# Combining the rows of eight experts per token: a chain on VectorE, or ScalarE, GpSimd and VectorE in turn

**Profile.** One profiled execution on the slowest core, in us unless ns is written; L12 is line 12 of the kernel. 1 busy time (PEld: TensorE's weight loads), 2 busy tenths in 40 slices (PEclk: granted clock), 3 DMA queues, 4 the chain that ended last, 5 costly groups with the idle time before them and its releaser, 6 DMA issues. The chain is left out here.

```text
span 2300.1 us, 43203 instructions
## 1 busy us (share of the span) xinstructions
PE 1939.4 (84%) x17023; PEld 1252.2 (54%) x17023; DVE 1805.8 (79%) x2804; ACT 1202.0 (52%) x1546; POOL 1015.8 (44%) x883
## 2 busy tenths in 40 slices
PE   3499999998999999899689997757989999886777
PEld 3267777776677777777455554432235555432323
DVE  6489999999999999999387776677865655567882
ACT  4577666666666666666234342501445555453345
POOL 2456666666666667664210001617750000036650
PEclk9799999999999999999899998956999999999898
DMA  4399998999999999999830000217126545523230
GB/s 131 99 169 173 175 171 159 172 162 169 166 166 164 172 159 173 168 169 168 201 149 0 0 0 19 83 54 188 43 56 140 144 121 129 146 59 93 85 90 31
DMA packets 750407, 282.68 MB, mean 123 GB/s; under 512 B 683234, under 2 KB 738582, under 8 KB 748554
## 3 DMA queue, kind: packets, MB, share of 16 engines
q1 hardware_dynamic: 737930, 254.89, 56.3%
q0 software_dynamic: 12288, 25.21, 3.8%
HBM read 82.64 MB, written 46.33 MB: 56 GB/s over the span
## 5 line engine op out<-in xcount | busy, mean ns | idle before, releaser
L708 DVE TENSOR_TENSOR a_rows<-a_probs,a_rows 128x1024 f16<-128x1024 f32 x272 | 526.9, 1975 | 5.5 <-ACT a_rows L755 4.9
L1605 DVE TENSOR_REDUCE s_pmax<-s_MX 128x1 f32<-128x512 f32 (+3 forms) x640 | 365.4, 606 | 179.6 <-PE s_MX L1389 85.8
L747 ACT ACTIVATE a_probs<-a_S,a_negmax 128x1024 f32<-128x1024 f32 (+7 forms) x384 | 316.6, 862 | 323.8 <-DVE a_negmax L693 168.6
L1535 ACT ACTIVATE s_PT<-s_ST 128x1024 f32<-128x1024 f32 (+3 forms) x320 | 278.7, 895 | 363.0 <-PE s_ST L1408 202.1
L625 PE MATMUL a_S<-k_part,acc 128*128 128x512 f16 (+3 forms) x1920 | 386.9, 350 | 11.5 <-ACT a_probs L747 6.0
L644 PE MATMUL a_O<-v_part,x 128*128 128x129 f16 x4368 | 280.3, 226 | 44.4 <-DVE a_out L702 33.0
L1386 PE MATMUL s_MX<-s_ks,s_qs 102*128 102x512 bf16 (+3 forms) x640 | 227.3, 375 | 98.9 <-DVE s_pmax L1605 77.9
L1282 POOL DMA_INDIRECT xT<-ye,take x128 | 131.0, 1023 | 405.6 <-DMA ye<-s_res 322.5
L644 PEld LDWEIGHTS a_O<-v_part,x 128*128 128x128 f16 x4368 | 268.9, 101 | 54.3 <-DVE a_out L702 40.3
L691 DVE TENSOR_REDUCE a_piecemax<-a_S 128x1 f32<-128x1024 f32 (+7 forms) x256 | 252.4, 986 | 42.8 <-PE a_S L625 31.1
L755 ACT CAST a_rows<-a_probs 128x1024 f16<-128x1024 f32 x272 | 271.8, 1048 | 18.1 <-DMA x<-a_rows 11.1
(11 more groups left out here) (205 smaller groups left out, 3195.2 us busy)
## 6 DMA issues: line engine op xcount, KB each, us to landing
xe<-zeros SPq DMA_DIRECT2D x8, 1024.0 KB, 16.8
s_rows<-xe SPq DMA_DIRECT2D x32, 256.0 KB, 3.1
ye<-s_res SPq DMA_DIRECT2D x32, 256.0 KB, 2.2
s_qs<-qd SPq DMA_DIRECT2D x96, 64.0 KB
s_wg<-in_gate SPq DMA_DIRECT2D x32, 192.0 KB, 3.3
s_wu<-in_up SPq DMA_DIRECT2D x32, 192.0 KB, 3.8
s_wd<-in_down SPq DMA_DIRECT2D x32, 192.0 KB, 4.2
s_ks<-kd SPq DMA_DIRECT2D x18, 256.0 KB, 9.2
```

Source lines behind the costliest of these rows:

```text
L708: v.tensor_tensor(rows[:, n % NR, HALF:], probs[:, n % NP, :], rows[:, n % NR, 0:HALF], ALU.subtract).then_inc(s["rows_low"], 1)
L747: ins = act.activation(probs[:, n % NP, here], S[USE["piece", n] % NS][:, here], ACT.Exp, bias=negmax[:, u % 4, e:e + 1])
L1535: act.activation(PT[:, u % 2, 2 * pr:2 * pr + 2, q0:CH], ST[pr][:, :, q0:CH], ACT.Exp).then_inc(s["exp_done"], 1)
L1605: ins = v.tensor_reduce(pmax[:, j % 2, hd, tt, r:r + 1], MX[n % 2][:, 0:w], AX.X, ALU.max)
```

**Timings so far.**

| | us |
|---|---|
| median of 3 runs (2302.45 to 2309.74) | 2305.47 |
| profiled execution, its own time | 2301.88 |
| span of the profile | 2300.1 |
| PE busy over the span | 1939.4 (84%) |
| DVE busy over the span | 1805.8 (79%) |
| ACT busy over the span | 1202.0 (52%) |
| POOL busy over the span | 1015.8 (44%) |
| stretch 2050 to 2100: PE, DVE, ACT, POOL busy of 50 | 33.79, 38.46, 21.67, 27.59 |
| stretch 2150 to 2200: PE, DVE, ACT, POOL busy of 50 | 37.39, 41.71, 17.89, 27.67 |
| stretch 2000 to 2050: PE, DVE, ACT, POOL busy of 50 | 45.96, 32.41, 26.86, 12.49 |

**Task.**

```python
logits = xf @ router_weight
topw, topi = top_k(softmax(logits), 8)
topw = topw / topw.sum(-1)
# each expert takes at most CAP = 128 tokens, in order
h = silu(xe @ gate_proj) * (xe @ up_proj)       # by expert
ye = h @ down_proj                              # [64, 128, 256]
contrib = where(valid, ye[se, pos], 0) * flat_w
out = zeros.at[tok].add(contrib)                # a token's eight rows, weighed and summed
x = x + attention(xn) * silu(out)               # second layer
```

**Modification.** A tile's eight rows are weighed in place by ScalarE, four in each of two units that follow each other. GpSimd then adds rows 4 to 7 onto rows 0 to 3 in one instruction, after it has issued the fetches of the next tile. VectorE does the last two halvings, two instructions three units after the first weighing. The tiles come every 3 1/3 units, from unit 103 on, where they came every 2 2/3 units from 104 on. The fetched rows have three buffers; the third lies in the place of the expert weights. Two semaphores of the setup are given back or left out, so that there are enough.

```diff
-        wg, wu = sb("wg", [P, NE, EP, KT, I]), sb("wu", [P, NE, EP, KT, I])
+        wgu = sb("wgu", [P, 2, NE, EP, KT, I])
+        wg, wu = wgu[:, 0], wgu[:, 1]
...
-        got = mem.xT[:].rearrange("p k (b c) -> p k b c", c=D)
+        got = [mem.xT[:, k, :].rearrange("p (b c) -> p b c", c=D) for k in range(2)]
+        got.append(wgu[:].rearrange("p a u e k i -> p (a u e k i)")[:, 0:TOPK * D].rearrange("p (b c) -> p b c", c=D))
...
-        AT_E, AT_F = 34, 104
+        AT_E, AT_F = 34, 103
...
-        def combined_by(u):
-            return max(0, min(NT * TOPK, 3 * (u - AT_F + 1)))
+        WEIGH_AT = [AT_F + -(-10 * t // 3) for t in range(NT)]
+        WEIGH = {WEIGH_AT[t] + a: (t, a) for t in range(NT) for a in range(2)}
+        SUM = {WEIGH_AT[t] + 3: t for t in range(NT)}
...
+            def add_halves(t):
+                pool.wait_ge(s["weighted"], TOPK * (t + 1))
+                row = got[t % 3]
+                pool.tensor_tensor(row[:, 0:4], row[:, 0:4], row[:, 4:8], ALU.add).then_inc(s["added"], 1)
+
             for t in range(NT):
-                if t >= 2:
-                    pool.wait_ge(s["combined"], TOPK * (t - 1))
+                if t >= 3:
+                    pool.wait_ge(s["combined"], t - 2)
                 for k in range(TOPK):
-                    pool.indirect_dma_start(got[:, t % 2, k, :], None, mem.ye, ...).then_inc(s[f"taken{t % 2}"], 16)
+                    pool.indirect_dma_start(got[t % 3][:, k, :], None, mem.ye, ...).then_inc(s[f"taken{t % 3}"], 16)
+                if t >= 1:
+                    add_halves(t - 1)
+            add_halves(NT - 1)
...
+            def weigh_results(t, a):
+                if a == 0:
+                    act.wait_ge(s[f"taken{t % 3}"], 16 * TOPK * (t // 3 + 1))
+                for k in range(4 * a, 4 * a + 4):
+                    now = got[t % 3][:, k, :]
+                    act.activation(now, now, ACT.Copy, scale=l1.weight[:, t, k:k + 1]).then_inc(s["weighted"], 1)
...
             def take_context(n):
-                act.wait_ge(s["combined"], TOPK * (2 * n + 2))
+                act.wait_ge(s["combined"], 2 * n + 2)
...
                 if kb == 0 and j > 0:
                     copy_out()
+                if u in WEIGH:
+                    weigh_results(*WEIGH[u])
...
-            def combine(n):
-                t, k = n // TOPK, n % TOPK
-                f, w = mem.f[:, t, :], l1.weight[:, t, k:k + 1]
-                if k == 0:
-                    v.wait_ge(s[f"taken{t % 2}"], 16 * TOPK * (t // 2 + 1))
-                    v.tensor_scalar(f, got[:, t % 2, 0], w, None, ALU.mult).then_inc(s["combined"], 1)
-                else:
-                    v.wait_ge(s["combined"], n)
-                    v.scalar_tensor_tensor(f, got[:, t % 2, k], w, f, ALU.mult, ALU.add).then_inc(s["combined"], 1)
+            def combine(t):
+                v.wait_ge(s["added"], t + 1)
+                row = got[t % 3]
+                own(v.tensor_tensor(row[:, 0:2], row[:, 0:2], row[:, 2:4], ALU.add))
+                v.tensor_tensor(mem.f[:, t, :], row[:, 0], row[:, 1], ALU.add).then_inc(s["combined"], 1)
...
-                for n in range(combined_by(u - 1), combined_by(u)):
-                    combine(n)
+                if u in SUM:
+                    combine(SUM[u])
```

More of the change, by code:

```diff
@@ L110, in setup_phase @@
         names = ("x_in0 x_in1 const_in rope_in wide_in0 wide_in1 wide_scaled wide_high wide_free x_out pool dve rstd_ready both_ready stat_ready "
-                 "xn_ready xg_ready turned high g_low x_low k_done k_free k_turned k_high k_low v_done v_high v_out")
+                 "xn_ready xg_ready turned high g_low x_low k_done k_free k_turned k_high v_done v_high v_out")
         s = {n: sem(n) for n in names.split()}
@@ L276, in _ @@
                     keys_low(n)
+            v.sem_inc(s["v_high"], -NC)
         @block.tensor
@@ L321, in _ @@
                     values(i)
+            pe.wait_ge(s["v_out"], NC)
+            pe.sem_inc(s["v_out"], -NC)
         @block.scalar
@@ L1219, in layer1_stream @@
         arrivals += [f"{n}{i}" for n in ("rows_in", "weights_in") for i in range(NE)]
-        names = ("sent taken0 taken1 combined q_free m_out msb_ready mp_ready mt_done mx_done mx_free st_done exp_done "
+        names = ("sent taken0 taken1 taken2 weighted added combined q_free m_out msb_ready mp_ready mt_done mx_done mx_free st_done exp_done "
                  "o_done oT_ready tr_done tr_free ctx_ready turned rT_ready gu_done tanhed hid_ready res_done res_ready "
@@ L1277, in _ @@
                 pool.wait_ge(s[f"stored{i}"], 16 * PAIRS // 2)
+            def add_halves(t):
+                pool.wait_ge(s["weighted"], TOPK * (t + 1))
+                row = got[t % 3]
+                pool.tensor_tensor(row[:, 0:4], row[:, 0:4], row[:, 4:8], ALU.add).then_inc(s["added"], 1)
             for t in range(NT):
-                if t >= 2:
-                    pool.wait_ge(s["combined"], TOPK * (t - 1))
+                if t >= 3:
+                    pool.wait_ge(s["combined"], t - 2)
                 for k in range(TOPK):
-                    pool.indirect_dma_start(got[:, t % 2, k, :], None, mem.ye, bass.IndirectOffsetOnAxis(l1.take[:, t, k:k + 1], 0),
-                                            bounds_check=E * CAP - 1, oob_is_err=False).then_inc(s[f"taken{t % 2}"], 16)
+                    pool.indirect_dma_start(got[t % 3][:, k, :], None, mem.ye, bass.IndirectOffsetOnAxis(l1.take[:, t, k:k + 1], 0),
+                                            bounds_check=E * CAP - 1, oob_is_err=False).then_inc(s[f"taken{t % 3}"], 16)
+                if t >= 1:
+                    add_halves(t - 1)
+            add_halves(NT - 1)
         @block.sync
```

**Outcome.** The kernel now needs 0.89% less time.

The changed kernel takes 2285.64 us (median of 4 runs, 2283.26 to 2286.14) against 2305.92 us before, measured beside it: a ratio of 0.9911, with a 95% interval of 0.9897 to 0.9925, so about 20 us less. The profiled execution took 2286.14 us, with a span of 2284.3.

What follows compares the result with a forecast made beforehand. VectorE was taken to bound the kernel before, GpSimd the changed one: last tile landing at 2245, then about 13 us of units and 17 of end, 2275 in place of 2300; forecast 2281 us, range 2266 to 2304.

Steps and rivals of the forecast that it cites:

- VectorE paces the units in the kernel before: From first fetch to end, VectorE's queue of 4 maxima (607 ns) and three steps (483 ns) sets the units' pace.
- 60 us off VectorE, 17 back, so the limit moves to GpSimd, and that is the gain: Combining: near 60 us of steps leave VectorE, about 17 us of adds return, GpSimd then limits; a gain of 25.
- the 3.9 forecast for GpSimd's pace: Attention units during fetching: GpSimd sets 3.9 us a unit; VectorE's share, near 3.4, fits under it.
- GpSimd needs 13.2 us a tile, the last one lands at 2245: GpSimd's fetches, 2.35 us add and small waits take 13.2 us a tile; the last tile lands at 2245.
- A weighing costs 0.38 us: ScalarE: 128 weighings at about 0.38 us each, 49 us, into an engine half idle.
- Seven short units of 13 us, an unchanged end of 17: After the last tile's weighing at unit 153: seven short units, about 13 us, then an unchanged end of about 17.
- GpSimd's fetches wait until VectorE frees a buffer: Fetches in the kernel before take 214 us but need only about 170; GpSimd waits for one of two buffers.
- The way to slower: weighings ahead of the exponentials that are not hidden, 2312: ScalarE's queue: if no weighing is hidden, 49 plus 17 us outweigh near 60 removed, about 2312; chance of slower 0.09.

**Why the prediction was right in its time and wrong in its reason.**

The main cause of the measured gain is where the work lies, and not which engine does it. VectorE's row maxima end with unit 140 of the 160 attention units; behind it VectorE is nearly free (busy 20.5 us of 54.4 from unit 140 to 159). Before, 108 of the 128 combining steps lay in units 104 to 139, three to a unit. At 2.4 steps to a unit there are about 86 in them, and 22 steps of 0.483 us, some 10 us, go where they cost little or nothing. The kernel before with only this spacing took 2286.66 us (ratio 0.9927), with spacing and third buffer 2283.83 (0.9916); the full change took 2285.64 (0.9911), and the full change at the old spacing 2302.86 (0.9990). With three buffers in each, the wider spacing shortened units 104 to 140 by 9.8 us when all was on VectorE (174.0 to 164.2), and 140 to 159 did not grow (46.6, 46.2).

Point by point:

- **VectorE paces the units in the kernel before.** Right up to unit 140. TensorE's idle time before its maxima fell from 53.4 to 28.4 us when VectorE had less to do. With GpSimd's add put back on VectorE (ten of 1.22 us ahead of unit 140, 12.2 us) units 104 to 140 took 13.7 us more, in part at a lower granted clock (0.89 after 0.94), and the kernel took 2292.30 us.
- **60 us off VectorE, 17 back, so the limit moves to GpSimd, and that is the gain.** This step failed. The relief is real, 14.6 us from unit 104 to 140 (149.6 against 164.2 with the same spacing and buffers and all steps on VectorE). But 16.5 us were given back between unit 140 and 159 (62.7 against 46.2) and 2.0 behind it, at a lower granted clock. Of the 16.5, 4.4 came back when the first add was put on VectorE. The other 12.1 stayed, with the weighings still on ScalarE, ahead of the exponentials and behind the fetches. ScalarE is half idle up to unit 140 (69.5 busy of 177.4 in the kernel before) and not behind it: there it was busy 35.4 of 46.2 us without the weighings and 50.9 of 62.7 with them. How the 12.1 us divide into its work, its waits for rows and the lower granted clock (0.91 after 1.00) was not tested. The prediction compared the change with the kernel before and never with the same spacing on VectorE, so it booked the spacing's gain to the relief. The limit also did not move as a whole: up to unit 140 it stayed partly with VectorE, and a unit took 4.16 us (149.6 for 36) in place of the 3.9 forecast for GpSimd's pace. At the end the chain of waits does run through GpSimd's fetches and adds, from 2194 to the landing at 2250, and then through ScalarE.
- **GpSimd needs 13.2 us a tile, the last one lands at 2245.** Close: the first weighing began at 2049.7, the last tile's at 2250.0, 15 intervals of 13.4 us. The fetches and adds themselves went as priced (1.30 us apart, and 2.36 for an add).
- **A weighing costs 0.38 us.** Too little: 0.50 each, 0.43 when four follow each other (1.70 us), 54 us of busy time in place of 49. The Trainium skill, ScalarE: Activation LUTs, section What ACT_TABLE_LOAD costs, gives 186 ns plus 0.833 ns an element, about 93 ns more for a pointer operand, and about the same overlap of neighbours. An estimate from these figures is 492 ns for one weighing, and the trace agrees (491 to 530).
- **Seven short units of 13 us, an unchanged end of 17.** From the last tile's landing at 2250.0 to the end it took 34.3 us in place of 30: 13.9 to the start of unit 159, close to the 13, and 20.4 from there to the end, where it had been 17.8. So the term that was too small is the end; it ran at a lower granted clock, as the rows show further down. Counted from its own start, the stretch from unit 153 to 159 took 19.7 us (11.8 with all on VectorE), since the exponentials stood behind the wait for the last rows in ScalarE's queue.
- **GpSimd's fetches wait until VectorE frees a buffer.** True, 43 us of waiting, and that was hardly on the path up to unit 140: a third buffer alone brought 3.4 us there. It brought 7.8 us behind unit 140, where one wait of 9.4 us for rows had been overlooked. The move of work needs the third buffer far more: with two the changed kernel took 2320.59 us, since each buffer passes through three engines before it is free.
- **The way to slower: weighings ahead of the exponentials that are not hidden, 2312.** It did not happen as a whole. Part of it is in the 12.1 us above. With the old spacing the weighings did stand in the way: ScalarE waited 30.4 us for rows ahead of its exponentials, and the gain was gone (2302.86), no more.

So 2281 was forecast and 2285.64 measured, and that they lie so close is in part luck. The relief was credited as if it lasted, and it was paid back behind unit 140; the spacing was never priced by itself, and its gain came into the sum only through the count of seven units behind the last tile.

What stays open: whether the relief can be kept, for instance by moving only the tiles before unit 140 off VectorE and leaving the last ones on it. That was not tried.

**What to carry to other kernels.**

Where a change moves work to other engines and also moves it in time, price the second alone: put the old work at the new place first, since an engine whose other work ends at a known point is free behind it. A helper engine that is half idle on average can be the slowest thing in the stretch that ends the kernel, and work handed on through several engines keeps its buffers longer, so count the buffers before counting on the relief.

**What the runs showed of the hardware.**

An add on GpSimd held up VectorE's own instructions. Here is the gate's product on VectorE (line 1692, eight times; shortest, median, longest in ns), which took at most 693 ns before:

```profile
L1692 DVE SCALAR_TENSOR_TENSOR s_gate<-s_gate,s_res x8: 691/692/2585, 2148.1 to 2279.6; 128x512 f32<-128x512 f32 x8
```

and the longest of them with GpSimd's add at that moment, both from the timelines of the kernel after:

```profile
2148.06 2.58 DVE L1692 SCALAR_TENSOR_TENSOR s_gate<-s_gate,s_res 128x512 f32<-128x512 f32 x1
```

```profile
2147.73 2.35 POOL L1287 TENSOR_TENSOR xT<-xT 128x1024 f32<-128x1024 f32 x1
```

The add ends at 2150.08, the product at 2150.64: it began 0.3 us after the add and got its own 0.69 us hardly before the add was through. A conversion of 128x16 in the row maxima's tail took 1417 ns in place of 175 (at most 440 before) under another add (2083.4 to 2084.9, the add to 2084.8). The Trainium skill, SBUF — State Buffer, section SBUF: two separate sides, says that VectorE and GpSimd share one pair of ports, held by one of them for a whole instruction, against VectorE's instructions with two SBUF inputs among others; the product agrees. With three such cases in 16 adds, some 3.6 us of VectorE's time in all, it is a side cost here.

The granted clock of TensorE was lower at the end of the changed kernel. Here the kernel before and the changed one are read from the start of unit 159 to the end (length, then busy time of PE, PEld, DVE, ACT, POOL, then granted clock, DMA share and GB/s; PEld is TensorE's weight loads):

```profile
2282.30:2300.10 17.80, 8.71 (x48) 5.44 (x45) 6.22 (x10) 3.56 (x7) 0.00 (x0) 0.87 0.09 29
```

```profile
2263.90:2284.30 20.40, 10.63 (x48) 6.63 (x45) 6.22 (x10) 3.56 (x7) 0.00 (x0) 0.64 0.08 26
```

The clock has two levels, 2.4 and 1.2 GHz; 0.87 and 0.64 of the full one are mixtures of them, the second with far more of the lower. TensorE was busy 8.7 and 10.6 us for the same 48 matmuls, and this end grew by 2.6 us. One would look for the reason in what came before. In the 18 us ahead of it in the kernel before, 2264 to 2282, TensorE had been busy for 17.87 us at a granted clock of 1.00; in the 20 us ahead of it in the changed kernel, 2244 to 2264, for 15.56 at 0.79, since it had to wait there for the last rows to be weighed. But the changed kernel with the old spacing speaks against that. These are its 20 us ahead of unit 159, and its end:

```profile
2260.50:2280.50 20.00, 19.87 (x135) 6.36 (x133) 2.77 (x4) 16.90 (x20) 0.00 (x0) 1.00 0.08 27
2280.50:2301.40 20.90, 10.92 (x48) 6.95 (x45) 6.22 (x10) 3.58 (x7) 0.00 (x0) 0.69 0.08 25
```

TensorE was busy for 19.87 of 20 us at the full clock, and the end still had 0.69 and took 20.9 us. So a low clock at the end does not need waits just ahead of it, and the 2 to 3 us by which the ends of these kernels differ cannot be booked to their adds or weighings; the cause is open.
